# Forty score maxima moved from the opening of an attention block into the end of the phase ahead of it, and a last layer norm moved into the experts' block

## The chip, the core and the metric

The kernel runs on one NeuronCore of a Trainium2 chip. Its time is the device time of one execution in microseconds (us), and lower is better. The engines are TensorE (PE in the rows; PEld is its weight load), VectorE (DVE), ScalarE (ACT), GpSimd (POOL) and SyncE (SP, which here only issues transfers). They run side by side and meet at semaphores.

## What is computed

The reference is a layer of RWKV time mixing and channel mixing, followed by an attention layer with a mixture of experts. Each of the two is set between layer norms:

```python
x = x + _layernorm(_L0_attn_ref(_layernorm(x, axis=-1), ...))   # time mix, channel mix
x = x + _layernorm(_L0_ffn_ref(_layernorm(x, axis=-1), ...))    # attention, experts
...
def _L0_ffn_ref(x, ...):
    h = _layernorm(x, ln1_g, ln1_b)
    q = (h @ Wq).reshape(Bb, Ss, H, Dh)   # k and v likewise
    scores = jnp.einsum('bqhd,bkhd->bhqk', q, k) / jnp.sqrt(jnp.float32(Dh))
    attn = jax.nn.softmax(scores, axis=-1)
    ctx = jnp.einsum('bhqk,bkhd->bqhd', attn, v).reshape(Bb, Ss, Dd)
    x = x + ctx @ Wo
    m = _layernorm(x, ln2_g, ln2_b)
    probs = jax.nn.softmax(xt @ Wg, axis=-1)     # top 2 of 8 experts for each token
    h1 = jax.nn.gelu(jnp.einsum('td,edf->etf', xt, W1) + b1[:, None, :])
    ye = jnp.einsum('etf,efd->etd', h1, W2) + b2[:, None, :]
    return x + moe_out                           # the chosen ye, weighted
```

x is 2 x 2048 x 256 in float32. There are 16 heads of 16 columns and 8 experts of 1024 hidden columns.

## The kernel before

Five blocks run one after another, and a barrier of all engines stands between two of them: `rwkv_phase`, `attention_phase`, `route_phase`, `expert_phase`, `last_norm`. Each engine runs its instructions in the order in which the code writes them, and waits at counted semaphores.

**The first phase** (`rwkv_phase`) takes the 4096 tokens in N = 8 chunks of 512, in software-pipelined steps: in step i, chunk i+2 is normalised and projected, chunk i+1 goes through the time mix, chunk i through the channel mix, and chunk i-1 gets its queries, keys and values (`qk`, `values`). The steps called 6 and 7 below are `step(6)` and `step(7)`, and `last` follows them. Each has a chain from engine to engine. On PE, step 6 ends with `channel_mix_out(6)`, 32 matmuls with `ffn_wv` (64 in the rows, where each stands twice), and with `turn_n2(7)`. Step 7 has `channel_mix_in(7)`, `channel_mix_gate(7)`, `channel_mix_out(7)`, and then `qk(6)` and `values(6)`; `last` has `turn_n3(7)`, `qk(7)` and `values(7)`. DVE's `channel_mix_out(i)` reads PE's result of that name; POOL then adds the residual, and DVE normalises the chunk (`norm_x2`, `norm_n3`), which `turn_n3` waits for. `split` on DVE makes `rest`, out of which ACT and POOL make the lower parts of the queries and keys. They are kept as three bf16 parts each, and SP stores them in `scr_parts`.

**The attention** (`attention_phase`) goes through 32 windows of 512 queries and 4 heads. The maximum of the scores over all keys is subtracted by three extra rows of the score matmul: the negative maximum, in three bf16 parts, stands in rows of the query stack. So a window can begin only when its maxima are known. They are found by *jobs*, 32 for each window: PE multiplies 128 queries by 512 keys for two heads (two matmuls of 64 rows, L1020), and DVE takes the maxima of the result (L1114). The jobs of window w+1 run beside window w. The first 40 jobs (32 of window 0, 8 of window 1) have no window to run beside: `first_jobs` stands ahead of window 0. Ahead of these, SP and ACT load the first queries and keys (`first_loads`). POOL splits the maxima (L1152), PE turns them (L1029), ACT copies them, and SP writes them into the query stack (`neg_max`, L970). SP's queue also carries the experts' weights: `beside.start` issues W1, b1, b2 and half of W2 ahead of `neg_max(0)`.

**The experts** (`expert_phase`) work through 71 tiles of 128 slots. POOL gathers the rows of a tile (L1608) and adds the results back by an accumulating scatter (L1613). At the block's start SP loads `x1`, 4 MB in one transfer (L1601). **The last norm** is a block of its own: eight pieces of 512 tokens are loaded, normalised (statistics on DVE, the power on POOL, the scaling on ACT), added to `x1` on DVE (L1819) and stored.

## Time and profile before

| what | value |
|---|---|
| median of 3 runs | 2661.6 us (2660.59 to 2663.53) |
| the profiled execution, its own time | 2657.86 us |
| its span, first to last instruction | 2656.1 us |
| PE busy, over the span | 2405.0 us (91%) |
| DVE busy | 1875.6 us (71%) |
| ACT busy | 1726.9 us (65%) |
| POOL busy | 557.9 us (21%) |
| mean granted clock of TensorE | 0.951 of full speed |

The shares are means over blocks with different limits. In the page's forty slices PE is at 99999 through the attention and the experts and falls at the borders: around 580 us, where the first phase hands over to the attention, around 2000 us (routing) and at the end. Times in the rows are us from the span's start. A timeline row gives start, duration, engine, line, operation, result and operands, and how many instructions were merged; in brackets the idle time ahead of it and what ended that.

### The profile page before, as it was taken

The page shows a single profiled execution, that of the slowest core. Times are in us where ns is not written, and L with a number is a line of the kernel's source. Part 1 is how long each engine was busy: PE and PEld are TensorE (multiplying, and loading weights), DVE is VectorE, ACT ScalarE, POOL GpSimd, SP SyncE. Part 2 cuts the span into 40 slices and gives each one's busy share as a digit, 9 for nine tenths or more (in the row PEclk, how much of TensorE's full clock was granted, in tenths as well). Part 3 has the DMA queues.
Part 4 walks back from the last instruction along what each step waited for, and adds up shares of the span by engine and source line. Part 5 has one row for each costly group of instructions (what it writes and reads, how often), then busy time and mean ns, then how long its engine had stood idle before and what let it go on. Part 6 is the DMA issues. An engine that isn't in the chain of part 4 may idle for free. (4 is left out here: it accounts for less than half of the span.)

```text
span 2656.1 us, 51963 instructions
## 1 busy us (share of the span) xinstructions
PE 2405.0 (91%) x20034; PEld 1253.5 (47%) x20035; DVE 1875.6 (71%) x2485; ACT 1726.9 (65%) x3444; POOL 557.9 (21%) x513
## 2 busy tenths in 40 slices
PE   4699999855999999999999999999966799999993
PEld 2466666531222222222222222222235799999992
DVE  6678888428999999999999999999617422233324
ACT  5467777321888888888888888888831434433333
POOL 2123222122011110110111111101110144334443
PEclk8799999875999999999999999999987899999996
DMA  2022221138121212112212222112035222222224
GB/s 95 8 72 72 79 80 64 64 115 274 22 34 30 42 32 32 34 32 40 41 22 38 40 28 42 25 35 77 8 99 168 80 36 37 38 36 36 36 36 138
DMA packets 127907, 153.82 MB, mean 58 GB/s; under 512 B 26112, under 2 KB 104448, under 8 KB 127456
## 3 DMA queue, kind: packets, MB, share of 16 engines
q1 hardware_dynamic: 113184, 130.93, 19.1%
q0 software_dynamic: 13632, 18.62, 4.3%
q8 instruction: 133, 2.18, 0.4%
q10 hardware_dynamic: 896, 1.57, 0.2%
q14 instruction: 62, 0.51, 0.1%
HBM read 94.57 MB, written 55.84 MB: 57 GB/s over the span
## 5 line engine op out<-in xcount | busy, mean ns | idle before, releaser
L1114 DVE TENSOR_REDUCE part_max<-ps_scores 128x2 f32<-128x1024 f32 x1024 | 1205.0, 1220 | 117.1 <-PE ps_scores L1020 89.3
L1098 ACT ACTIVATE probs<-ps_scores_t 128x512 f32<-128x512 f32 x2048 | 1106.0, 596 | 188.7 <-PE ps_scores_t L1037 126.6
L1050 PE MATMUL ps_ctx<-probs,v_tiles 128*32 128x512 f32 x4096 | 533.4, 595 | 8.5 <-ACT probs L1098 7.3
L1037 PE MATMUL ps_scores_t<-expert_w 99*32 99x512 bf16 (+1 forms) x4096 | 318.1, 384 | 6.5 <-DMA expert_w<-neg_max_rows 6.3
L1037 PE MATMUL ps_scores_t<-q_stack,k_stack 99*32 99x512 bf16 (+1 forms) x4096 | 317.5, 383 | 5.2 <-ACT probs L1098 5.0
L1645 PEld LDWEIGHTS e_up<-e_xT,e_own 128*128 128x128 f32 x2272 | 267.0, 193 | 6.1 <-issue 2.6
L1645 PE MATMUL e_up<-e_xT,e_own 128*128 128x128 f32 x2272 | 267.6, 276 | 2.0 <-ACT e_xT L1683 2.0
L1683 ACT ACTIVATE e_xT<-e_xt,expert_vec 128x128 f32<-128x128 f32 x142 | 57.2, 453 | 319.8 <-PE e_xt L1635 319.8
L1657 PE MATMUL e_down<-expert_w,e_hT 128*128 x1136 | 256.8, 379 | 0.0
L1724 DVE TENSOR_TENSOR e_y_whole<-e_down,expert_b 128x256 f32<-128x256 f32 x71 | 30.1, 424 | 297.5 <-PE e_down L1657 297.5
L1020 PE MATMUL ps_scores<-expert_w 64*128 64x512 bf16 x1024 | 194.8, 404 | 41.0 <-DMA expert_w<-scr_parts 21.5
L1657 PEld LDWEIGHTS e_down<-expert_w,e_hT 128*128 128x128 f32 x1136 | 210.4, 190 | 25.7
L1037 PEld LDWEIGHTS ps_scores_t<-q_stack,k_stack 99*32 99x32 bf16 (+1 forms) x4096 | 95.1, 96 | 233.5 <-ACT probs L1098 148.2
L1037 PEld LDWEIGHTS ps_scores_t<-expert_w 99*32 99x32 bf16 (+1 forms) x4096 | 93.2, 96 | 230.6 <-ACT probs L1098 138.5
L1613 POOL DMA_INDIRECT scr_x_mid<-e_y,target x71 | 136.5, 1923 | 249.3 <-DVE e_y L1727 246.5
L1020 PE MATMUL ps_scores<-k_stack,q_stack 64*128 64x512 bf16 x1024 | 185.0, 386 | 0.0
L862 POOL TENSOR_TENSOR ctx_inv<-ctx_inv,ctx_minus_one 128x16 f32<-128x16 f32 x32 | 93.2, 2912 | 401.8 <-DMA ctx_inv<-ctx_sums 401.8
L1050 PEld LDWEIGHTS ps_ctx<-probs,v_tiles 128*32 128x32 f32 x4096 | 96.7, 108 | 144.1 <-ACT probs L1098 98.8
L1694 ACT ACTIVATE e_hT<-e_up,e_bias 128x128 f32<-128x128 f32 x568 | 154.1, 393 | 3.0 <-PE e_up L1645 2.9
L1020 PEld LDWEIGHTS ps_scores<-expert_w 64*128 64x128 bf16 x1024 | 48.1, 93 | 209.7 <-issue 110.0
L1152 POOL TENSOR_TENSOR neg_max_parts<-neg_max,neg_max_parts 128x16 bf16<-128x16 f32 x32 | 6.8, 214 | 593.1 <-DVE neg_max L1120 593.1
L662 PE MATMUL ps<-mixed,ffn_wk 128*128 128x512 f32 x256 | 114.7, 607 | 11.2 <-DVE mixed L270 11.2
(232 smaller groups left out, 2390.9 us busy)
## 6 DMA issues: line engine op xcount, KB each, us to landing
expert_w<-in_W SPq DMA_DIRECT2D x16, 1024.0 KB, 12.1
scr_parts<-qk_parts SPq DMA_DIRECT2D x8, 1536.0 KB, 7.1
expert_w<-scr_parts SPq DMA_DIRECT2D x76, 128.0 KB, 5.7
scr_v_aug<-v_aug SPq DMA_DIRECT2D x8, 1024.0 KB, 4.3
v_tiles<-scr_v_aug SPq DMA_DIRECT2D x32, 256.0 KB, 2.8
k_stack<-scr_parts SPq DMA_DIRECT2D x48, 128.0 KB, 5.2
q_stack<-scr_parts SPq DMA_DIRECT2D x48, 128.0 KB, 5.7
x_in<-in_x SPq DMA_DIRECT2D x8, 512.0 KB, 6.0
```

The costliest lines, as they stand in the source:

```text
L662: ins = pe.matmul(ps[:, bank, :], wt[:, d, o * P:(o + 1) * P], rhs(d), start=(d == 0), stop=(d == CH - 1))
L862: pool.tensor_tensor(self.inv[:], self.inv[:], self.mone[:], ALU.pow).then_inc(self.inverse, 1)
L1020: ins = pe.matmul(psM[:, n % 2, i, :], qst[par][lead(h), h, QW * qc + P * a:QW * qc + P * a + P], kst[par][lead(h), h, QW * c:QW * c + QW] ...
L1037: ins = pe.matmul(psS[c:c + COLS, n % 3, :], kst[par][all_rows(h), h, kt * P + c:kt * P + c + COLS], qst[par][all_rows(h), h, QW * qc:QW * ...
L1050: ins = pe.matmul(psC[32 * h:32 * h + 32, :], vt[:, kt, 32 * h:32 * h + 32], pb[kt % 2][:, h, :], start=(kt == 0), stop=(kt == KT - 1))
L1098: act.activation(pb[kt % 2][:, h, :], psS[:, ring(w, kt, h) % 3, :], ACT.Exp, scale=DH ** -0.5).then_inc(S("ring_read"), 1)
L1114: v.tensor_reduce(pmx[:, 2 * p:2 * p + 2, a, c], psM[:, n % 2], AX.X, ALU.max).then_inc(S("max_read"), 1)
L1613: pool.indirect_dma_start(scr["x_mid"], bass.IndirectOffsetOnAxis(ap=target[:, j:j + 1], axis=0), y[j % 2][:], None, compute_op=ALU.add).t ...
L1645: ins = pe.matmul(psU[par][:, f, :], own[par][:, d, f * P:(f + 1) * P], xT[:, d, :], start=(d == 0), stop=(d == CH - 1))
L1657: ins = pe.matmul(psD[par][:, 0:C], hT[par][:, f, :], w2[:, e, f, :], start=(f == 0), stop=(f == FT - 1))
L1683: ins = act.activation(xT[:, d, :], psX[:, d, :], ACT.Identity, scale=vec[:, VEC.index("ffn_ln2_g"), d:d + 1], bias=vec[:, VEC.index("ffn_ ...
L1694: ins = act.activation(hT[par][:, f, :], psU[par][:, f, :], ACT.Gelu_apprx_tanh, bias=bias[par][:, f:f + 1])
```

## The change

The first 40 jobs leave the attention block. A new class `AttentionHead` issues them in steps 6 and 7 and in `last` of the first phase, between the instructions that stand there; the job's two matmuls go into PSUM banks that are free at that place (`HEAD_BANK`). The attention block begins with window 0 at once. For this the first query and key stacks, which lie where the experts' W2 comes later, must be writable during the first phase, so the first phase's own tiles that are no longer read by then (`mixed`, `x_in`, `n1`, `k` and others) take that place, and the stacks are loaded over them in step 6. The last norm becomes a class `LastNorm` whose methods are called at the end of `expert_phase`, without a block of its own; its last piece is finished on DVE alone. The load of `x1` becomes eight pieces, each behind four turned tiles.

The places of the first phase's tiles, and SP's and POOL's parts of the first phase:

```diff
-def rwkv_phase(nc, x, vecs, w, out_scr):
+def rwkv_phase(nc, x, vecs, w, out_scr, w2, head):
...
+        mx = in_w2(0, 3, CH, CT)
+        xin = in_w2(3072, NQ, C)
+        n1 = in_w2(4096, NQ, C)
+        z, kk_, vv_ = (in_w2(n, CH, CT) for n in (5120, 6144, 7168))
+        exps = in_w2(8192, 4, CH, CT)
+        hid = in_w2(12288, HID // P, W)
...
                 def step(i, par):
+                    if i == N - 2:
+                        for n, count in (("parts_stored", 16 * N // B), ("proj", 6 * N), ("n1", N), ("h0", N)):
+                            sp.wait_ge(S(n), count)
+                        head.load_keys(sp)
...
+                            head.load_queries(sp)
                         sp.wait_ge(S("v_aug"), i)
...
+                    if i == N - 2:
+                        head.load_rest(sp)
...
+                head.store(sp)
...
+                        head.fill_ones(pool)
...
+                head.neg_max(pool)
```

DVE's part of the first phase:

```diff
-                def split(i):
+                def split(i, beside=()):
                     for m in range(4):
+                        head_maxima(beside[m:m + 1])
                         v.wait_ge(S("part0"), 4 * i + m + 1)
...
                 def last():
                     channel_mix_out(N - 1)
+                    head_maxima(range(24, 25))
...
                     stats_pair("4", X1)
+                    head_maxima(range(25, 26))
                     norm_n3(N - 1)
-                    split(N - 1)
+                    split(N - 1, range(26, 30))
+                    head_maxima(range(30, HEAD_JOBS))
...
+                    if i == N - 2:
+                        head_maxima(range(4))
+                    if i == N - 1:
+                        head_maxima(range(4, 24))
```

PE's part, in `channel_mix_out`, with the new functions for a job:

```diff
+                    if i == N - 2:
+                        def beside(n):
+                            if n == 16:
+                                pe.wait_ge(S("x1"), N)
+                                pe.wait_ge(head.loaded, 16 * 4 * len(LEAD))
+                            if n >= 16 and n % 4 == 0:
+                                head_scores(n // 4 - 4)
+                    elif i == N - 1:
+                        def beside(n):
+                            if n % 2 == 0:
+                                head_scores(8 + n // 2)
...
+def HEAD_BANK(n):
+
+    if 4 <= n < 24:
+        return (6, 2, 4)[(n - 4) % 3]
+    if 26 <= n < 30:
+        return (0, 6)[n % 2]
+    return 2 if n >= 30 and n % 2 == 0 else 6
...
+    def scores(self, pe, n, ps):
+        m, j = divmod(n, JOBS)
+        p, a, c = job_parts(j)
+        for i in range(2):
+            h = 2 * p + i
+            ins = pe.matmul(ps[:, i, :], self.qst[lead(h), h, QW * m + P * a:QW * m + P * a + P],
+                            self.kst[lead(h), h, QW * c:QW * c + QW], start=True, stop=True)
+        ins.then_inc(self.max_scores, 1)
...
+        v.tensor_reduce(self.pmx[:, 2 * p:2 * p + 2, a, c], ps, AX.X, ALU.max).then_inc(self.max_read, 1)
```

The attention block, SP and PE, and the two blocks behind it:

```diff
-                first_loads(sp, 0)
                 for c in range(4):
                     load_v(0, 0, c)
                 sp.wait_ge(S("consts"), 1)
                 beside.start(sp)
-                neg_max(0)
...
-                for n in first_jobs:
-                    job(n)
-                    if n == JOBS + PER_KT - 1:
-                        turn(0)
...
+                for n in range(NS):
+                    sp.wait_ge(S("x_turned"), 4 * n + 4)
+                    sp.dma_start(x1[:, NQ * n:NQ * n + NQ, :], rows[:, NQ * n:NQ * n + NQ, :]).then_inc(
+                        pre.x1_loaded, 16)
+                norm.load_and_store(sp, S("y_added"), 16 * NT)
...
+        for q in self.rows(last):
+            v.tensor_scalar(self.xm[:, q, :], self.xm[:, q, :], self.mv[:, q, 0:1], None, ALU.subtract)
+        residual(last - 1)
+        v.drain()
+        v.wait_ge(self.rstd, self.NS)
+        for q in self.rows(last):
+            ins = v.scalar_tensor_tensor(self.x1[:, q, :], self.xm[:, q, :], self.rs[:, q:q + 1], self.x1[:, q, :],
+                                         ALU.mult, ALU.add)
```

`fill_ones` is three memsets of 32 partitions of the stacks, `store` the four small transfers of the negative maxima. A job waits on PE for the release of its bank: `head_scores(n)` waits until DVE has read the last earlier job in the same bank.

On PE, `channel_mix_out(7)` stands in these rows before, with the steps around it (`ffn_wr` is the gate ahead of it, `q_w` is `qk(6)` behind it).

```order
L649 MATMUL ps<-ident,n 128x128 x8
L656 MATMUL ps<-ffn_wr,mixed 128x256 x8
L656 MATMUL ps<-ffn_wv,hidden 128x256 x32
L662 MATMUL ps<-hT,q_w 128x512 x4
L662 MATMUL ps<-hT,k_w 128x512 x4
```

With the change the same place reads so (L1000 are the jobs, two matmuls each; `expert_w2` is the place that the stacks and `hidden` now share). The pattern of the last two rows goes on through sixteen jobs.

```order
L688 MATMUL ps<-ident,n2 128x128 x8
L704 MATMUL ps<-ffn_wr,mixed2 128x256 x8
L1000 MATMUL ps<-expert_w2 128x512 x10
L704 MATMUL ps<-ffn_wv,expert_w2 128x256 x2
L1000 MATMUL ps<-expert_w2 128x512 x2
L704 MATMUL ps<-ffn_wv,expert_w2 128x256 x2
L1000 MATMUL ps<-expert_w2 128x512 x2
```

Four jobs and the first of the sixteen (ten matmuls) moved ahead of `channel_mix_out(7)`, and one job between each two of its matmuls.

On DVE, the end of the first phase stands so with the change, from `norm_n3(6)` in step 7 on (L1009 are the jobs' maxima; `sig<-sig,ps` is `channel_mix_out(7)`, `rest` is `split`). Rows without L1009 stand in the same order before.

```order
L287 TENSOR_SCALAR n<-X_tile,mean_var,rstd 128x256 x4
L1009 TENSOR_REDUCE head_part_max<-ps 128x2 x20
L356 TENSOR_TENSOR sig<-sig,ps 128x1024
L1009 TENSOR_REDUCE head_part_max<-ps 128x2
L268 BN_STATS stats<-sig 128x6 x4
```

Twenty reductions stand ahead of DVE's `channel_mix_out(7)`, and one between it and the statistics.

## Rows read from the trace of the kernel before

**Rows 1.** Timeline of POOL in the attention block: its first instruction, and a filling.

```profile
591.64 0.31 POOL L1849 MEMSET expert_zero_row<- 128x256 f32 x1 [12.44 <-POOLq L798]
...
600.75 3.50 POOL L1145 MEMSET expert_w<- 32x4096 bf16 x1
```

**Rows 2.** Timeline of PE: the attention's first jobs, and window 0's first scores.

```profile
598.43 1.04 PE L1020 MATMUL ps_scores<-expert_w 64*128 64x512 bf16 x4 [21.50 <-DMA expert_w<-scr_parts]
...
649.68 1.93 PE L1037 MATMUL ps_scores_t<-expert_w 99*32 99x512 bf16 x16 [6.34 <-DMA expert_w<-neg_max_rows]
```

**Rows 3.** Timeline of DVE: 32 of the 40 jobs.

```profile
599.16 36.29 DVE L1114 TENSOR_REDUCE part_max<-ps_scores 128x2 f32<-128x1024 f32 x32 [24.32 <-PE ps_scores L1020]
```

**Rows 4.** Stretches: us, busy time of each engine, granted clock, DMA share, GB/s.

```profile
524.00:530.00 6.00, 5.63 (x13) 4.54 (x14) 0.00 (x0) 0.31 (x1) 0.00 (x0) 0.50 0.00 0
600.00:640.00 40.00, 21.48 (x71) 3.77 (x71) 39.87 (x37) 1.54 (x2) 15.56 (x9) 0.50 1.04 345
```

**Rows 5.** Timeline of PE, first phase's end: channel_mix_out(6), channel_mix_out(7), qk(7).

```profile
477.90 13.98 PE L656 MATMUL ps<-ffn_wv,hidden 128*128 128x256 f32 x64
...
524.37 17.14 PE L656 MATMUL ps<-ffn_wv,hidden 128*128 128x256 f32 x64 [4.81 <-ACT hidden L622]
...
564.61 5.44 PE L662 MATMUL ps<-hT,q_w 128*128 128x512 f32 x8 [1.54 <-ACT hT L544]
```

**Rows 6.** Timeline of DVE, last steps of the first phase.

```profile
482.72 1.38 DVE L261 TENSOR_SCALAR n<-x,mean_var,rstd 128x256 f32<-128x256 f32 x4 [1.19 <-POOL rstd L189]
...
541.61 1.22 DVE L330 TENSOR_TENSOR sig<-sig,ps 128x1024 f32<-128x1024 f32 x1 [32.61 <-PE ps L656]
...
574.15 0.69 DVE L352 TENSOR_TENSOR rest<-ps,qk_parts 128x512 f32<-128x512 f32 x1 [1.03 <-ACT qk_parts L552]
```

**Rows 7.** Timeline of PE in window 2: two jobs, and what follows them.

```profile
728.34 0.74 PE L1020 MATMUL ps_scores<-expert_w 64*128 64x512 bf16 x4
729.00 0.62 PE L1037 MATMUL ps_scores_t<-expert_w 99*32 99x512 bf16 x8
```

**Rows 8.** Timeline of DVE and, below, of POOL near the program's start.

```profile
8.82 3.87 DVE L261 TENSOR_SCALAR n<-x_in,mean_var,rstd 128x256 f32<-128x256 f32 x4 [1.78 <-POOL rstd L194]
...
9.56 2.67 POOL L214 MEMSET scan<- 128x3078 f32 x1
```

**Rows 9.** Transfers, three stretches: count, KB each, median us from issue to landing.

```profile
scr_parts<-qk_parts SPq DMA_DIRECT2D x1, 1536.0 KB, 9.4
...
k_stack<-scr_parts SPq DMA_DIRECT2D x4, 128.0 KB, 7.0
...
e_x_slots<-scr_xn,token POOLq DMA_INDIRECT x71, 2.7
```

**Rows 10.** Timeline of SP: the first v tiles, the first negative maxima.

```profile
603.46 2.53 SPq L963 DMA_DIRECT2D v_tiles<-scr_v_aug  x4
...
641.48 3.25 SPq L970 DMA_DIRECT2D expert_w<-neg_max_rows  x4
```

**Rows 11.** Timeline of POOL: maxima of windows 1 and 2.

```profile
683.07 0.22 POOL L1152 TENSOR_TENSOR neg_max_parts<-neg_max,neg_max_parts 128x16 bf16<-128x16 f32 x1 [46.00 <-DVE neg_max L1120]
...
723.75 0.21 POOL L1152 TENSOR_TENSOR neg_max_parts<-neg_max,neg_max_parts 128x16 bf16<-128x16 f32 x1 [17.03 <-DVE neg_max L1120]
```

**Rows 12.** Timeline where the experts begin: POOL's first gather, PE's first transpose.

```profile
2081.48 1.74 POOL L1608 DMA_INDIRECT e_x_slots<-scr_xn,token  x1 [49.78 <-SPq L1598]
...
2090.72 0.69 PE L1635 MATMUL e_xt<-ident_f,e_x_slots 128*128 128x128 f32 x2 [11.85 <-DMA e_x_slots<-scr_xn,token]
```

**Rows 13.** Timeline of the end: last scatter, first loads, DVE's residuals.

```profile
2612.59 1.55 POOL L1613 DMA_INDIRECT scr_x_mid<-e_y,target  x1 [2.84 <-DMA scr_x_mid<-e_y,target]
2620.61 3.85 SPq L1775 DMA_DIRECT2D expert_w<-scr_x_mid  x8
...
2646.39 1.22 DVE L1819 TENSOR_TENSOR x_outer<-x_outer,expert_w 128x1024 f32<-128x1024 f32 x1
...
2651.92 1.23 DVE L1819 TENSOR_TENSOR x_outer<-x_outer,expert_w 128x1024 f32<-128x1024 f32 x1 [2.54 <-ACT expert_w L1799]
```

More of the change, by code:

```diff
@@ L1 @@
+import math
 from contextlib import ExitStack
@@ L185, in _ @@
                 pool.nop().then_inc(S("consts"), 1)
+                head.constants(pool)
                 def rstd(n, i):
@@ L368, in stats_x, with head_maxima @@
                     stats_pair("0", xin)
+                def head_maxima(jobs):
+                    for n in jobs:
+                        head.maxima(v, n, ps[:, HEAD_BANK(n):HEAD_BANK(n) + 2, :])
                 def first():
@@ L595, in last @@
                     h1_out(N - 1)
+                    head.copy_turned(act, ps[:, 4, :])
                 def step(i, par):
@@ L651, in transposes, with head_scores, tokens @@
                     return ins
-                def tokens(bank, lhs, rhs, n):
+                def head_scores(n):
+                    same = [m for m in range(n) if HEAD_BANK(m) == HEAD_BANK(n)]
+                    if same:
+                        pe.wait_ge(head.max_read, same[-1] + 1)
+                    head.scores(pe, n, ps[:, HEAD_BANK(n):HEAD_BANK(n) + 2, :])
+                def tokens(bank, lhs, rhs, n, beside=None):
                     for q in range(NQ):
                         for k in range(n):
+                            if beside:
+                                beside(n * q + k)
                             ins = pe.matmul(tok(bank)[:, q, :], lhs(k, q), rhs[:, k, :], start=(k == 0),
@@ L706, in qk @@
                             pe.wait_ge(S("rest"), 4 * i)
+                        if i == N - 2 and m == 0:
+                            pe.wait_ge(head.max_read, 24)
                         channels(QK[m], (qw, kw)[m // 2], m % 2, lambda d: hT[:, d, :]).then_inc(S("qk"), 1)
+                        if i == N - 2 and m == 0:
+                            head_scores(24)
+                        if i == N - 1 and m < 3:
+                            head_scores(27 + m)
                 def values(i):
@@ L763, in last @@
                     turn_n3(N - 1)
+                    pe.wait_ge(S("v_aug"), N - 1)
+                    head_scores(26)
                     qk(N - 1)
                     values(N - 1)
+                    pe.wait_ge(S("rest"), 4 * N - 2)
+                    for n in range(30, HEAD_JOBS):
+                        head_scores(n)
+                        if n == 36:
+                            pe.wait_ge(S("rest"), 4 * N)
+                            head.turn(pe, ps[:, 4, :])
                 def step(i, par):
@@ L864, in divide, with attention_phase @@
         pool.tensor_tensor(self.csb[:], self.csb[:], self.inv_rows[:], ALU.mult).then_inc(self.divided, 1)
-def attention_phase(nc, scr, beside, out):
+def attention_phase(nc, scr, beside, out, head):
     with ExitStack() as ctx:
@@ L1582, in expert_phase @@
         UNROLL = 4
+        NS = N // NQ
         assert (L - 2) % UNROLL == 0
@@ new lines, in __init__ @@
+        self.x1, self.x1_loaded = x1, x1_loaded
+        self.xm = space.rearrange("p e k c -> p (e k) c")[:, 0:N, :]
+        self.st = sb("stats", [P, N, 6])
+        self.mv = sb("mean_var", [P, N, 2])
+        self.rs = sb("rstd", [P, N])
+        self.nb = sb("minus_mean", [P, N])
+        self.mhalf = sb("minus_half", [P, NQ])
+        self.mone = sb("minus_one", [P, NQ])
+        self.xin = scr["x_mid"][0:B * T].rearrange("(p n) d -> p n d", p=P)
+        self.dst = out.rearrange("b t d -> (b t) d").rearrange("(p n) d -> p n d", p=P)
@@ new lines, in __init__, with part, rows, load_and_store @@
+        self.loaded = [nc.alloc_semaphore(f"c_loaded{n}") for n in range(self.NS)]
+        self.stats_done, self.rstd, self.shift, self.norm, self.done, self.stored = (
+            nc.alloc_semaphore("c_" + n) for n in ("stats", "rstd", "shift", "norm", "done", "stored"))
+    @staticmethod
+    def part(n):
+        return slice(NQ * n, NQ * n + NQ)
+    @staticmethod
+    def rows(n):
+        return range(NQ * n, NQ * n + NQ)
+    def load_and_store(self, sp, added, count):
+        sp.wait_ge(added, count)
+        for n in range(self.NS):
+            sp.dma_start(self.xm[:, self.part(n), :], self.xin[:, self.part(n), :]).then_inc(self.loaded[n], 16)
+        for n in range(self.NS):
+            sp.wait_ge(self.done, n + 1)
+            sp.dma_start(self.dst[:, self.part(n), :], self.x1[:, self.part(n), :]).then_inc(self.stored, 16)
+        sp.wait_ge(self.stored, 16 * self.NS)
@@ new lines, in deviations @@
+    def deviations(self, pool):
+        pool.memset(self.mhalf[:], -0.5)
+        pool.memset(self.mone[:], -1.0)
+        pool.drain()
+        for n in range(self.NS):
+            at = self.part(n)
+            pool.wait_ge(self.stats_done, n + 1)
+            pool.tensor_tensor(self.rs[:, at], self.rs[:, at], self.mhalf[:], ALU.pow).then_inc(self.rstd, 1)
+            if n < self.NS - 1:
+                pool.drain()
+                pool.tensor_tensor(self.nb[:, at], self.mv[:, at, 0], self.rs[:, at], ALU.mult)
+                pool.drain()
+                pool.tensor_tensor(self.nb[:, at], self.nb[:, at], self.mone[:], ALU.mult).then_inc(self.shift, 1)
```

351 lines of the change are left out of this document (185 added, 166 removed).

## Prediction

> **What bounds the kernel now.** I looked first at the page's slices for the places where no engine is full, then at the timeline of each engine there. One such place is where the attention begins. Its block opens at 591.64 [rows 1], but window 0's first scores stand at 649.68 [rows 2]. In these 58.0 us PE first waits 21.5 us for queries and keys. Then DVE reduces, 32 jobs in 36.29 us, or 1.13 each [rows 3], and PE waits for it. At last PE waits 6.34 us for the negative maxima, which stand in SP's queue behind the weights [rows 2]. While this goes on TensorE is at a granted clock of 0.50, the lower of its two levels (1.2 of 2.4 GHz), and the transfers are full at 345 GB/s [rows 4]. So the jobs, and not PE's work, hold these 58 us.
>
> The change puts the jobs into the last steps of the first phase, where a chain from PE to DVE, POOL and ACT and back sets the end. PE's row there is `channel_mix_out(7)`, 17.14 us where the same work takes 13.98 in step 6 [rows 5]: its first 6 us are at 0.50 [rows 4]. Beside it DVE stands idle for 32.61 us [rows 6]. That is the room.
>
> **The change, part by part.**
>
> *The block's opening.* It loses 58.0 us. First scores can't stand at the barrier itself; the lower bound is 0, and the first hand-over of the old jobs (PE at 598.43, DVE at 599.16 [rows 2, 3]) took 0.7. I take 0.7.
>
> *Step 6, jobs 0 to 3.* On a busy PE two jobs take 0.66 us from their start to that of the next work [rows 7], so one job is 0.33 and four are 1.3. All four use one bank, so PE must wait for each reduction; but four matmuls of `ffn_wv` (4/32 of 13.98, 1.75 us) lie between two jobs, and with the job's own 0.33 they cover a full hand-over of 0.73 + 1.13. The four reductions lie in DVE's idle time ahead of its `channel_mix_out(6)`. POOL's three fillings of 3.50 [rows 1] come just ahead, beside DVE's `norm_n2(7)`. Such a normalisation took 3.87 beside a memset [rows 8] and 1.38 without one [rows 6]: up to 2.5 later for DVE, of which job 0's place in the second half of `channel_mix_out(6)` covers a part. I add 0.8 (bounds 0 and 2.5). Step 6: 2.1. SP issues 24 loads of 128 KB in this step, ahead of stores that nobody waits for soon. The queries are the late ones; they follow the store of `h1`. A load lands in at most 7.0 us under full queues [rows 9], and PE asks for them half way through `channel_mix_out(6)`, 7 us after its start. Bounds 0 and 4; I take 0.
>
> *Step 7, jobs 4 to 23.* Four of them go into PE's idle 4.81 us ahead of `channel_mix_out(7)` [rows 5] and cost nothing. Sixteen go between its matmuls: 16 x 0.33 = 5.3. With 13.98 of its own it would take 19.3 at the upper level, 2.1 more than now. If the low stretch of 6 us stays, 3.2 more. DVE needs 16 x 1.13 = 18.1 and keeps up. I take 4.0 (bounds 2.1 and 5.4), and half a hand-over, 0.6, because DVE's own `channel_mix_out(7)` now follows the last reduction. Its followers are POOL's `x2`, `norm_x2` and `norm_n3(7)`, and through that `qk(7)`: all of the phase's rest comes later by this sum.
>
> *Last step.* Job 24 lies beside POOL's residual, job 25 beside POOL's power, job 26 in the wait for `qk(7)`; nothing for them. Jobs 27 to 29 stand between DVE's subtractions of `split(7)`, where DVE has 1.03 us between two [rows 6] and a job needs 1.13, and PE's `qk(7)` is longer by 3 x 0.33. I take 1.0. Jobs 30 to 39 are 10 x 1.13 = 11.3 us behind `values(7)`. They lie beside the last store of `scr_parts`, which needs 9.4 us to land [rows 9] and holds the barrier now. With the four small stores of the maxima in the queue behind it I take 0.5 (bounds 0 and 3). The first phase ends 2.1 + 4.0 + 0.6 + 1.0 + 0.5 = 8.2 us later.
>
> *Window 1.* This is where a stall goes. SP's queue now opens with the v tiles, then the experts' weights, then eight query and key loads for the next unit, and only then the maxima of window 1. Before, the span from the issue of the v tiles (603.46 [rows 10]) to the landing of the maxima behind the weights (649.68 [rows 2]) was 46.2 us. I take off 3 for the head's own loads that were still queued, and add 5 for the eight loads ahead (7.0 to land under full queues [rows 9]): the maxima land 48 us after the block opens. Window 1 wants them earlier. A window takes 40.7 us (683.07 to 723.75 [rows 11]), the first one by my estimate 0.6 more because it starts at the low clock, so PE is ready for window 1 at 0.7 + 41.3 = 42. The stall is 6 us, and as the stall ahead of window 0 was about as long I add 1.0 for a cold start: 7.0. Bounds: 0, if the queue is through in time, and 17, if the maxima land 58 us after the opening, as they do now.
>
> *The experts.* POOL's first gather is issued at 2081.48 for 1.74 us, and PE gets its rows at 2090.72 [rows 12], with the 4 MB of `x1` on the way. A gather lands 2.7 us after its issue [rows 9]; counted from the issue's end that is 2085.9, a gain of 4.8, and from its start 6.5. I take 5.5. The pieces of `x1` come later, each behind four tiles, beside gathers that are issued ahead of need.
>
> *The end.* The last scatter is issued until 2614.14 and, as the one before, lands 2.84 later, at 2617.0. The loads now start then and not at 2620.61 [rows 13]: 3.6. Of the last piece, DVE's end was 2653.15. With the change, behind `residual(5)` at 2647.61 come four subtractions (1.4, as in [rows 6]), `residual(6)` (1.22) and four combined operations (1.4): 2651.6, so 1.5 less. POOL's power is ready by then. Together 5.1.
>
> **Sum**: 58.0 - 0.7 - 8.2 - 7.0 + 5.5 + 5.1 = 52.7 us less. The profiled execution took 2657.86 us, so it would take 2605.2. The median of the runs shown is 3.7 above the profiled one, and 2661.6 - 52.7 gives **2609**.
>
> **Rivals.**
>
> *No stall at window 1.* The transfers have fewer bytes ahead of them (the head's loads are gone) and the block opens with an empty queue. Then the 7.0 are not lost: 2602. For it: without the head's loads the queue may reach its full rate at once. Against it: the 46.2 us above. Chance 0.18.
>
> *The loads are the bound of the opening.* The 345 GB/s [rows 4] say that the queue was full all that time, and jobs and loads ran side by side; what I call the jobs' time may be the loads' time. Then window 1's maxima land 58 us after the opening, and 10 more are lost: 2619. Against it: PE's 21.5 us of waiting lay ahead of the weights. Chance 0.10.
>
> *The clock stays low.* PE's stream is cut into short pieces with waits between. In the old jobs, with PE busy 21.48 of 40 us, the clock was 0.50 throughout [rows 4]. If `channel_mix_out(7)` runs at that level, it takes 2 x 13.98 and 16 jobs of 0.52 (two in 1.04 [rows 2]), 36 us, which is 15 above the 21.1 in my sum: 2624. Against it: between the new jobs PE has work of its own, 0.87 us for each, and waits little. Chance 0.10. The Trainium skill has a page for it ("TensorE: Matmul & The Clock Gate", section "A second HAM failure mode: psum-queue depth-cycling"): cycling through PSUM banks makes PE idle in small pieces, and the clock goes back and forth between its levels. By that rule the low stretch would not end inside `channel_mix_out(7)`, and the time would be this rival's; no stretch of this trace shows jobs between other matmuls in that phase.
>
> *The first gather is slow by itself*, and `x1` had no part in it. Then 5.5 are not won: 2614. Chance 0.07.
>
> *The other side: jobs in the chain.* The chain at the phase's end needs PE and DVE in turn. If each job costs it a full hand-over, 0.73 from PE's start to DVE's [rows 2, 3] and 1.13 on DVE, 40 jobs cost 74 us instead of 8.2, and the kernel takes 2675, slower by 13. It decides from (52.7 + 8.2) / 40 = 1.5 us for a job. Against it: DVE's 32.61 us of idle [rows 6], in which half of the jobs lie. Chance 0.03.
>
> **How the numbers follow.** My forecast, 2604 to 2614, has 0.50; what is left, 0.02, are smaller mixtures. The range reaches from 2596 (no stall, low ends of the first phase's costs) to 2621 (the loads as bound, and a little more); it leaves out the clock's rival, the slower one and a remainder. About 0.2%, 5.3 us here, is what a measurement of this kernel can tell from no change. All cases but the slower one are faster by much more than that: faster 0.96, same 0.01, slower 0.03.
>
> **What would show it.** In the profile of the changed kernel: PE's `channel_mix_out(7)` with its jobs takes 20 to 23 us; the first phase's barrier is 5 to 11 us later; scores begin within 1 us behind it; a wait of PE for the negative maxima of some 6 us stands ahead of window 1, and none ahead of window 2; the first gather is waited for 5 us less; the last loads start at once when the last scatter has landed. Wrong would be: waits of PE for DVE between the jobs of more than 0.3 us each, a clock of 0.50 through step 7, PE waiting for the first queries in `channel_mix_out(6)`, or v tiles that come late in window 0.

## The result, and the profile after

The changed kernel takes 2622.5 us (median of 4 runs, 2619.1 to 2623.5) against 2661.1 us of the kernel before beside it: a ratio of 0.9852, 95% interval 0.9836 to 0.9867. It is faster, by 38.6 us and not by the 52.7 of the forecast; 2622.5 lies 1.5 us above the range. The profiled executions differ by 34.5 us (spans 2656.1 and 2621.6): that of before is 3.2 below its median, that of after 0.8 above. The places below are compared in these two.

Timeline of the changed kernel, in order of time; the columns are those of the timelines ahead of the prediction, and matmuls are counted as in the rows, where each of the code's f32 matmuls stands twice. First the step with jobs 0 to 3:

```profile
478.31 7.07 PE L704 MATMUL ps<-ffn_wv,expert_w 128*128 128x256 f32 x32
483.12 11.19 DVE L287 TENSOR_SCALAR n<-x,mean_var,rstd 128x256 f32<-128x256 f32 x4 [1.19 <-POOL rstd L209]
483.15 3.51 POOL L990 MEMSET expert_w<- 32x4096 bf16 x1
485.63 1.99 PE L704 MATMUL ps<-ffn_wv,expert_w 128*128 128x256 f32 x8
486.69 3.56 POOL L991 MEMSET expert_w<- 32x4096 bf16 x1
490.20 3.64 POOL L992 MEMSET expert_w<- 32x4096 bf16 x1
494.24 1.21 DVE L1009 TENSOR_REDUCE head_part_max<-ps 128x2 f32<-128x1024 f32 x1
495.50 0.61 PE L1000 MATMUL ps<-expert_w 64*128 64x512 bf16 x2 [7.88 <-DVE head_part_max L1009]
496.04 3.78 PE L704 MATMUL ps<-ffn_wv,expert_w 128*128 128x256 f32 x8
504.40 1.04 PE L688 MATMUL ps<-ident,n 128*128 128x128 f32 x8
...
537.79 0.51 PE L1000 MATMUL ps<-expert_w 64*128 64x512 bf16 x2 [2.77 <-ACT expert_w L661]
...
543.49 0.39 PE L1000 MATMUL ps<-expert_w 64*128 64x512 bf16 x2
543.81 1.13 PE L704 MATMUL ps<-ffn_wv,expert_w 128*128 128x256 f32 x4
544.87 0.39 PE L1000 MATMUL ps<-expert_w 64*128 64x512 bf16 x2
...
561.66 1.21 DVE L356 TENSOR_TENSOR sig<-sig,ps 128x1024 f32<-128x1024 f32 x1
...
615.07 0.32 POOL L2018 MEMSET expert_zero_row<- 128x256 f32 x1 [11.18 <-POOLq L885]
615.11 1.47 PE L1214 MATMUL ps_scores_t<-expert_w 99*32 99x512 bf16 x12 [4.92 <-PEq L885]
650.72 0.22 POOL L1016 TENSOR_TENSOR head_neg_max_parts<-head_neg_max,head_neg_max_parts 128x16 bf16<-128x16 f32 x1 [24.17 <-DVE head_neg_max L1290]
656.08 2.98 SPq L1155 DMA_DIRECT2D expert_w<-head_neg_max_rows  x4
698.32 0.21 POOL L1016 TENSOR_TENSOR head_neg_max_parts<-head_neg_max,head_neg_max_parts 128x16 bf16<-128x16 f32 x1 [17.54 <-DVE head_neg_max L1290]
...
2058.80 1.74 POOL L1765 DMA_INDIRECT e_x_slots<-scr_xn,token  x1 [50.27 <-POOLq L1405]
2062.42 0.69 PE L1792 MATMUL e_xt<-ident_f,e_x_slots 128*128 128x128 f32 x2 [6.22 <-DMA e_x_slots<-scr_xn,token]
...
2583.53 1.55 POOL L1770 DMA_INDIRECT scr_x_mid<-e_y,target  x1 [2.99 <-DMA scr_x_mid<-e_y,target]
```

The reader is to see four things. **VectorE's normalisation of chunk 7 takes 11.19 us where it took 1.38** [rows 6], and ends 0.5 us behind the last of GpSimd's three fillings (L990 to L992) beside it. Job 0's reduction follows at 494.24, TensorE has waited 7.88 us for it, and its next eight matmuls take 3.78 us, at the lower clock (0.50 from 495.50 to 499.80), where eight of them took 1.99 ahead of the wait. **The block opens at 615.07** instead of 591.64 [rows 1], 23.4 later; forecast were 8.2. **Scores begin at 615.11**, 0.04 behind the opening. **The windows**: maxima of window 1 come 35.65 us after the opening (before 33.39 after the first scores, [rows 2, 11]), those of window 2 47.60 after these (before 40.68 [rows 11]).

What TensorE waits for between 600 and 800 us, from the view of waits (us in total, times, longest), and for the first gather:

```profile
PE ps_scores_t L1214 <- DMA expert_w<-head_neg_max_rows: 5.4, 1, 5.4
...
PE e_xt L1792 <- DMA e_x_slots<-scr_xn,token: 6.2, 1, 6.2
```

The sum, forecast against the two profiles:

| term | forecast | measured |
|---|---|---|
| block's opening to first scores | -57.3 | -58.0 |
| step 6 | +2.1 | +12.3 |
| step 7 | +4.6 | +7.4 |
| last step to the barrier | +1.5 | +3.4 |
| window 0 slower | 0.6, left out of the sum | +2.2 |
| window 1's wait, cold start in it | +7.0 | +6.9 |
| first gather | -5.5 | -5.6 |
| end | -5.1 | -5.4 |
| sum | -52.7 | -36.8 |

The three rows of the first phase stand by what is late where: PE's `turn_n2(7)` at 504.40 by 12.7 (0.4 of it already at 478.31; before it stood at 491.72, below), VectorE's reading of `channel_mix_out(7)` at 561.66 by 20.05 [rows 6], the block by 23.4. The gather's row is the time from the first issue on POOL to the second (10.21 before, 4.59 after), the end's that from the last scatter's issue to the end of the span (43.5 and 38.1). That row of the kernel before:

```profile
491.72 1.04 PE L649 MATMUL ps<-ident,n 128*128 128x128 f32 x8
```

The measured sum is 2.3 us more than the 34.5 that were gained. These were lost outside its rows: 0.4 ahead of step 6, 0.5 from window 2's maxima to window 31's and 2.2 from these to the first gather (178.6 us where it was 176.4), less 0.8 that the experts' tiles gave back. Why the last window and the routing took longer stays open.

### The profile page after: what moved, and what is told of

The parts are those of the page before. It is cut to its first block and busy times, and to the rows that moved or that the text cites. A ratio compares the mean times of both kernels' runs of the same rounds, so it can differ in the third digit from the quotient of the medians.

```text
span 2621.6 us, 51944 instructions
## 1 busy us (share of the span) xinstructions
PE 2405.4 (92%) x20034; PEld 1251.0 (48%) x20035; DVE 1889.1 (72%) x2492; ACT 1726.0 (66%) x3440; POOL 557.2 (21%) x511
## 5 line engine op out<-in xcount | busy, mean ns | idle before, releaser
L1284 DVE TENSOR_REDUCE head_part_max<-ps_scores 128x2 f32<-128x1024 f32 x984 | 1160.2, 1222 | 100.3 <-PE ps_scores L1197 73.1
L1840 ACT ACTIVATE e_xT<-e_xt,expert_vec 128x128 f32<-128x128 f32 x142 | 57.3, 454 | 312.7 <-PE e_xt L1792 312.7
L1197 PE MATMUL ps_scores<-expert_w 64*128 64x512 bf16 x944 | 171.1, 388 | 0.1
L1197 PEld LDWEIGHTS ps_scores<-k_stack,q_stack 64*128 64x128 bf16 x1024 | 47.7, 92 | 162.0 <-issue 95.1
L1016 POOL TENSOR_TENSOR head_neg_max_parts<-head_neg_max,head_neg_max_parts 128x16 bf16<-128x16 f32 x32 | 6.8, 214 | 549.2 <-DVE head_neg_max L1290 548.4
```

What stands on the lines that cost most here:

```text
L1197: ins = pe.matmul(psM[:, n % 2, i, :], qst[par][lead(h), h, QW * qc + P * a:QW * qc + P * a + P], kst[par][lead(h), h, QW * c:QW * c + QW] ...
L1284: v.tensor_reduce(pmx[:, 2 * p:2 * p + 2, a, c], psM[:, n % 2], AX.X, ALU.max).then_inc(S("max_read"), 1)
L1840: ins = act.activation(xT[:, d, :], psX[:, d, :], ACT.Identity, scale=vec[:, VEC.index("ffn_ln2_g"), d:d + 1], bias=vec[:, VEC.index("ffn_ ...
```

## The experiments

All are changes of the changed kernel but `last_norm_only`; medians are of 4 or 5 runs, and each set of them had its own runs of the kernel before beside it (medians 2659.6 to 2661.6).

### Where the fillings stand

`ones_after_n3`:

```diff
-                    if i == N - 2:
+                    if i == N - 1:
                         for n, count in (("proj", 6 * N), ...):
                             pool.wait_ge(S(n), count)
+                        pool.wait_ge(S("n3"), N - 1)
                         head.fill_ones(pool)
```

> The changed kernel with one edit: GpSimd's three fillings of the constant rows stand behind norm_n3(6) in the first phase's last step instead of beside norm_n2(7) one step earlier. Theory (the fillings hold VectorE's normalise back, everything else in step 6 follows from that): norm_n2(7) takes 1.38 us again instead of 11.19, job 0 is reduced near 486, turn_n2(7) stands near 493.5 instead of 504.4, the attention block opens 10 to 11 us earlier, near 604.5, and the median falls from 2622.5 to 2610-2614. Rival (the jobs' hand-overs between TensorE and VectorE inside channel_mix_out(6), with the low clock behind them, are what costs): the normalise is short but turn_n2(7) stays behind 500, the block opens behind 611, median 2618-2623.

`ones_in_24_pieces`:

```diff
-        pool.memset(self.kst[96:128, 0::2], 1.0)
...
+        for t in range(0, T, 256):
+            pool.memset(self.kst[96:128, 0::2, t:t + 256], 1.0)
...
```

> The changed kernel with one edit: the three fillings stay where they are, beside norm_n2(7), but each is issued as eight instructions of an eighth of the columns (24 in all, about 0.45 us each by 3.5 us for a whole one). Theory (a SBUF-to-SBUF instruction of VectorE waits for the end of the GpSimd instruction that runs, and gets in between two): norm_n2(7)'s four instructions take 0.35 us and up to 0.5 us of waiting each, 1.9 to 3.6 us together, end near 486, the block opens near 606-608, median 2612-2616. Rival (VectorE is held for as long as GpSimd has fillings to do, or the two share a bandwidth so that only the sum of the bytes counts): the four end near 494 as before, the block opens near 615, median 2620-2624.

`norm_other_form`:

```diff
+                        if n == "2" and i == N - 1:
+                            ins = v.scalar_tensor_tensor(dst[:, q, :], src[:, q, :], mv[n][:, q, 0:1],
+                                      r[:, q:q + 1].to_broadcast([P, C]), ALU.subtract, ALU.mult)
+                            continue
                         ins = v.tensor_scalar(dst[:, q, :], src[:, q, :], mv[n][:, q, 0:1], r[:, q:q + 1], ...
```

> The changed kernel with the fillings where they were, beside norm_n2(7), whole; norm_n2(7) alone is written with another instruction, a scalar_tensor_tensor whose second tensor is the deviation's reciprocal spread over the columns, in place of a tensor_scalar. Theory (only some of VectorE's instructions wait for a running filling, tensor_scalar among them; the residual's tensor_tensor and the mixes, of which the trace shows none beside a filling, need not): the four take about 0.35 to 0.4 us each again, 1.4 to 1.7 together, the block opens 10 to 11 us earlier, median 2610-2614. Rival (each instruction of VectorE that goes from SBUF to SBUF waits, whatever its form): 11 us for the four, median 2620-2624.

| run | median us | ratio to before, 95% | `norm_n2(7)` us | block opens |
|---|---|---|---|---|
| changed kernel | 2622.5 | 0.9836-0.9867 | 11.19 | 615.07 |
| ones_after_n3 | 2612.2 | 0.9806-0.9835 | 1.38 | 604.35 |
| ones_in_24_pieces | 2613.9 | 0.9812-0.9839 | 2.53 | 605.60 |
| norm_other_form | 2610.9 | 0.9803-0.9830 | 1.67 | 604.44 |

The view of one line gives least, median and longest duration in ns of the four instructions; first the changed kernel:

```profile
L287 DVE TENSOR_SCALAR n<-x,mean_var,rstd x4: 396/3673/3683, 483.1 to 493.9; 128x256 f32<-128x256 f32 x4
```

and with the fillings in pieces, and then that run's timeline:

```profile
L287 DVE TENSOR_SCALAR n<-x,mean_var,rstd x4: 686/688/699, 484.0 to 485.8; 128x256 f32<-128x256 f32 x4
```

```profile
483.99 2.53 DVE L287 TENSOR_SCALAR n<-x,mean_var,rstd 128x256 f32<-128x256 f32 x4 [1.19 <-POOL rstd L209]
484.02 0.52 POOL L991 MEMSET expert_w<- 32x512 bf16 x1
484.58 0.57 POOL L992 MEMSET expert_w<- 32x512 bf16 x1
485.10 0.66 POOL L993 MEMSET expert_w<- 32x512 bf16 x1
```

Of the four instructions one takes 396 ns and the others some 3.67 us, one filling each: such an instruction of VectorE gets in only between two of GpSimd's. With pieces of 0.52 us each takes 0.69, and GpSimd's pieces grow a little too (0.57, 0.66). The bytes are the same, so it is no shared bandwidth. The other form of the instruction doesn't wait for a filling's end: its four take 0.48 us each (least 478, longest 486 ns), all beside the first whole filling.

```profile
482.79 1.67 DVE L288 SCALAR_TENSOR_TENSOR n<-x,mean_var,rstd 128x256 f32<-128x256 f32 x4 [1.19 <-POOL rstd L209]
482.82 3.51 POOL L994 MEMSET expert_w<- 32x4096 bf16 x1
493.88 1.04 PE L692 MATMUL ps<-ident,n 128*128 128x128 f32 x8
```

TensorE's next step then starts at 493.88, as with late fillings (493.81). So the fillings cost 10.2 us of step 6: the 12.3, less the 2.1 that are left with late fillings (493.81 against 491.72 before). The medians fall by 8.6 to 11.6, or by 7.1 to 10.5 when each is set against the kernel before that ran beside it.

The 2.1 that are left are the four jobs alone, 0.52 each. That they equal the forecast's 2.1 is luck: of the forecast's, 0.8 was for the fillings and only 1.3, or 0.33 each, for the jobs.

The Trainium skill has the rule ("SBUF — State Buffer", section "Who interferes with whom"): a `tensor_scalar` of VectorE in its two-port mode and a GpSimd instruction exclude each other for a whole instruction, whoever starts second waits, and VectorE's reductions never take part. An instruction of VectorE with two inputs from SBUF is held up, by the Trainium skill's same section, only by GpSimd instructions that read SBUF, and not by one that only writes it, as a memset does. By that rule the trace agrees in all three: the 3.67 us, the form without a wait, and the old reductions of 1.13 us that ran beside fillings of 3.50 unharmed [rows 1, 3]. No row names the mode or shows who started first (the first of the four stands 0.03 us ahead of the filling that it waits for), and as the old reductions read PSUM, the trace alone doesn't tell whether their form or their source spared them.

### The stall at window 1

`w2_behind_window1`:

```diff
-        self.load_w2(sp, range(4, E_))       # the end of ExpertLoads.start
...
                     for qc in range(3):
+                        if u == 0 and qc == 1:
+                            beside.load_w2(sp, range(4, E_))
```

> The changed kernel with one edit: the four loads of the upper half of W2 (4 MB) are issued behind the store of window 1's maxima instead of at the attention block's start. Theory (the store of the maxima lands late because it is queued behind the loads): TensorE's wait of 5.4 us for it falls below 1 us, the turn of window 2's maxima comes 5 to 7 us earlier, median 2615-2618. Rival 1 (the reductions of window 1's maxima or their turn are late, whatever the loads do): the wait stays above 4 us, median 2621-2624. Rival 2 (the loads stand in SyncE's row ahead of window 0's output now, and window 2's maxima land late instead): a new wait of 3 us or more at window 2, median 2619-2625.

Measured: 2615.3 us (0.9807 to 0.9834), and in its timeline:

```profile
650.59 0.22 POOL L1016 TENSOR_TENSOR head_neg_max_parts<-head_neg_max,head_neg_max_parts 128x16 bf16<-128x16 f32 x1 [24.16 <-DVE head_neg_max L1292]
653.63 2.98 SPq L1155 DMA_DIRECT2D expert_w<-head_neg_max_rows  x4
691.25 0.22 POOL L1016 TENSOR_TENSOR head_neg_max_parts<-head_neg_max,head_neg_max_parts 128x16 bf16<-128x16 f32 x1 [9.41 <-DVE head_neg_max L1292]
```

TensorE shows no wait for the maxima any more, and those of window 2 come 40.66 us behind those of window 1 instead of 47.60. The store is issued 2.4 us earlier (653.63, 656.08) and lands at once; most of the 6.9 was its landing behind 4 MB in queues that moved 361 GB/s over the block's first 41 us. The loads now stand ahead of window 0's output in SyncE's row, and no wait comes of it.

### The last layernorm's part

`last_norm_only` is the kernel before with that part alone; the other two put the residual's load back to the block's start, in pieces and whole:

```diff
                 for n in range(NS):
-                    sp.wait_ge(S("x_turned"), 4 * n + 4)         # residual_at_once
                     sp.dma_start(x1[:, NQ * n:NQ * n + NQ, :], rows[:, NQ * n:NQ * n + NQ, :]).then_inc(...
...
+                sp.dma_start(x1[:], rows).then_inc(pre.x1_loaded, 16)   # residual_in_one, in the loop's place
```

> The kernel before with the last layernorm's part of the change alone (in the experts' block, the residual loaded in eight pieces behind the first gathers). Theory: the experts' first gather is waited for 6.2 us instead of 11.85, and the end is shorter by 5.4 us, so 11-12 us less than before: ratio near 0.9957, median 2648-2652. Rival (the first gather is as slow without the residual's load beside it): only the end's 5.4 us, median 2654-2657.

> The changed kernel with the residual's eight pieces issued at the experts' block's start, one behind the other, without waiting for tiles to be turned. Theory (the load beside it is what made the first gather late): the first gather is waited for 11 to 12 us instead of 6.2, the second comes 5 us later, median 2627-2629. Rival (the gather was late before for another reason, such as code that is fetched at the block's start): the wait stays near 6.2, median 2621-2624.

> The changed kernel with the residual in one transfer at the experts' block's start, as the kernel before has it. With eight pieces at the start the first gather was waited for 9.4 us, against 6.2 with late pieces and 11.85 before. Theory (the rest of the difference is the size of one transfer in the queues ahead of the gather): a wait of 11 to 12.5 us, and 10 us from the first gather's issue to the second's, median 2626-2630. Rival (the rest came from something else at the block's start, which this change has moved): 9 to 10 us, median 2623.5-2626.

Medians 2649.6 (0.9940 to 0.9967), 2624.6 and 2628.9. The waits of TensorE for the first gather, a run each in this order:

```profile
PE e_xt L1640 <- DMA e_x_slots<-scr_xn,token: 6.2, 1, 6.2
```

```profile
PE e_xt L1791 <- DMA e_x_slots<-scr_xn,token: 9.4, 1, 9.4
```

```profile
PE e_xt L1789 <- DMA e_x_slots<-scr_xn,token: 12.0, 1, 12.0
```

The part alone gives its 10 us. The gather's lateness was the residual's load: 6.2 us without it, 12.0 with it in one transfer. My theory for the pieces at the start (11 to 12) was off: they make the wait 9.4, and their median lies above the rival's range (to 2624) and below the theory's (from 2627). So the eight transfers at the start cost about half of what the one does.

### The price of a job, and the versions built on it

`ones_late_w2_late` is the two edits above together, and the next four are made on it.

> The two earlier edits together: the fillings behind norm_n3(6), and the upper half of W2 behind the store of window 1's maxima. Theory (the held normalise and the stall at window 1 are two separate losses): the block opens near 604.4 and window 1 has no wait for its maxima, so the gains of 10.7 and 7.1 add up, median 2602-2607. Rival (they share something, so that the second gain is mostly in the first): median 2609-2612.

It takes 2604.9 us (0.9774 to 0.9801), so the two losses are separate and add up. `jobs_in_pairs`, `no_jobs_in_step7` and `pe_kept_busy`:

```diff
-                            if n % 2 == 0:
+                            if n % 4 == 0:
                                 head_scores(8 + n // 2)
+                                head_scores(9 + n // 2)          # jobs_in_pairs
...
-                        def beside(n): ...
+                        beside = None                            # no_jobs_in_step7
...
+                        if n >= 36:                              # pe_kept_busy
+                            for _ in range(22 if n == HEAD_JOBS - 1 else 2):
+                                pe.matmul(ps[:, 5, :], head.qst[lead(0), 0, 0:P], head.kst[lead(0), 0, 0:QW], ...
```

> The two edits together, and the sixteen jobs of channel_mix_out(7) issued two by two ahead of every eight matmuls instead of one by one ahead of every four. Theory (a job between these matmuls costs 0.51 us and not 0.33, of which 0.19 is paid at each change from the jobs' bf16 matmuls back to f32 ones): eight changes less, channel_mix_out(7) with its jobs 1.5 us shorter than the 23.7 us of the run with the late fillings, median 1 to 2 us lower. Rival (the price is VectorE's 1.23 us a reduction and 0.16 between two, which TensorE waits for): 16 times 1.39 stay, no change or up to 1.5 us longer, as the bank of a pair's second job is free later.

> The two edits together, without the sixteen jobs of channel_mix_out(7): neither their matmuls nor their reductions are made, and the maxima of half of window 0's queries stand at a constant instead. Theory (0.51 us a job): channel_mix_out(7) falls from 23.7 us to 16-17 us, the block opens 7 to 8 us earlier, median 7 to 8 us lower. Rival (0.33 a job as I had it, the rest being the clock, which comes back with the jobs gone or not): 4 to 5.5 us lower.

> The two edits together, and TensorE given matmuls whose result nobody reads: two behind each of the last four jobs and 22 behind the last, until about the barrier. Theory (window 0 loses 2.2 us because TensorE has stood idle before it and starts at a granted clock of 0.50): the clock is near 1.00 from the opening on, the turn of window 1's maxima comes 35.3 us or less after the opening instead of 37.5, median 2 us lower. Rival (window 0 is slow because of the loads beside it): the turn stays at 37.5, and the time is the same or up to 1 us longer.

Timelines of the runs with both edits alone, with pairs, and without these jobs:

```profile
528.35 0.50 PE L1001 MATMUL ps<-expert_w 64*128 64x512 bf16 x2 [2.77 <-ACT expert_w L662]
...
552.45 1.95 PE L711 MATMUL ps<-hT,q_w 128*128 128x512 f32 x4 [0.35 <-DVE head_part_max L1010]
```

```profile
526.04 1.04 PE L1002 MATMUL ps<-expert_w 64*128 64x512 bf16 x4 [2.77 <-ACT expert_w L662]
...
532.36 0.61 PE L1002 MATMUL ps<-expert_w 64*128 64x512 bf16 x4
532.90 1.99 PE L705 MATMUL ps<-ffn_wv,expert_w 128*128 128x256 f32 x8
534.83 0.60 PE L1002 MATMUL ps<-expert_w 64*128 64x512 bf16 x4
...
530.33 17.13 DVE L1011 TENSOR_REDUCE head_part_max<-ps 128x2 f32<-128x1024 f32 x14 [1.28 <-PE ps L1002]
547.61 1.96 PE L711 MATMUL ps<-hT,q_w 128*128 128x512 f32 x4 [0.41 <-DVE head_part_max L1011]
```

```profile
528.39 15.77 PE L705 MATMUL ps<-ffn_wv,expert_w 128*128 128x256 f32 x64 [2.77 <-ACT expert_w L662]
544.00 1.88 PE L711 MATMUL ps<-hT,q_w 128*128 128x512 f32 x4
```

Without its sixteen jobs `channel_mix_out(7)` takes 15.6 us to the next work and with them 24.1: 0.53 each, where I had 0.33. The median falls by 6.3, to 2598.7 (a version that leaves work out), less than the theory's 7 to 8 and more than the rival's 4 to 5.5; the opening comes 7.6 earlier. In the changed kernel's rows above a job and four matmuls take 1.38 us (543.49 to 544.87); four matmuls alone are 0.87 (13.98 us by 16, [rows 5]), so 0.51 are the job's. Is it VectorE's pace, 1.23 for a reduction and 0.16 of idle time, that sets these 1.38? Step 6 says no. There, with late fillings, VectorE is idle for 1.02 us or more ahead of each reduction:

```profile
487.60 1.23 DVE L1010 TENSOR_REDUCE head_part_max<-ps 128x2 f32<-128x1024 f32 x1 [1.02 <-PE ps L1001]
```

A job and eight matmuls take 2.25 us, and eight matmuls alone 1.75, so the job again costs 0.50. In pairs, 2.47 for two jobs and eight matmuls, a job costs 0.36. So part of the price is paid at each change between the jobs' matmuls and those of `ffn_wv`; my 0.33 came from two jobs among bf16 matmuls [rows 7]. The two kinds differ in type (bf16, f32), in rows (64, 128) and in columns (512, 256), and no run separates which of these the change is paid for. Pairs save 2.5 us of `channel_mix_out(7)`, and the median is 2602.5 (0.9766 to 0.9792), 2.5 lower, though the runs of the two overlap (2600.6 to 2605.6 and 2604.1 to 2607.3). There VectorE's reductions stand without a gap, fourteen in 17.13 us, so VectorE's pace is the bound in pairs and larger groups would bring nothing.

`pe_kept_busy` is slower, 2610.1 us (0.9795 to 0.9822), by more than either theory said. Its windows, with the granted clock ahead of the share and rate of the transfers:

```profile
598.00:601.80 3.80, 3.80 (x13) 1.54 (x13) 3.69 (x4) 0.26 (x1) 0.00 (x0) 0.50 1.03 357
601.80:611.40 9.60, 9.60 (x23) 3.11 (x21) 1.45 (x2) 0.00 (x0) 0.00 (x0) 0.50 0.19 64
```

The clock had fallen before the added matmuls began and stayed at 0.50 through all of them, though TensorE was busy for the whole 9.6 us. They held the barrier, and the block opened 7.2 us later. So TensorE did not enter window 0 at the higher clock, which was the point.

Whether window 0's 2.2 us come from the low clock at its start or from the loads beside it, the runs show in part all the same. Window 0 (from the opening to window 1's maxima), with the granted clock and the transfers' rate over its first 41 us:

| run | window 0, us | clock | GB/s |
|---|---|---|---|
| before (from the first scores) | 33.39 | 0.95 | 18 |
| changed kernel | 35.65 | 0.90 | 361 |
| w2_behind_window1 | 35.66 | 0.90 | 284 |
| ones_late_w2_late | 35.66 | 0.90 | 284 |
| jobs_in_pairs | 34.69 | 0.93 | 284 |
| pe_kept_busy | 34.25 | 0.94 | 284 |

At one clock the rate makes no difference (361 or 284 GB/s), and at one rate the window is shorter the higher its clock. So at least 1.4 of window 0's 2.2 us go with the low clock at its start, and not with how many bytes come in beside it; the other 0.8 are not taken apart.

Last, the maxima turned earlier in the version with pairs:

```diff
-                        if n == 36:
+                        if n == 33:
```

> The run with late fillings, late W2 and jobs in pairs, and window 0's maxima turned behind job 33 instead of job 36. Theory (the store of the maxima, 4.6 us of issue behind the turn, ends last ahead of the barrier): the turn stands 2.7 us earlier, the block opens 2 to 2.7 us earlier against the last subtraction, median 2599-2601. Rival (the store of scr_parts or VectorE's last reductions end last, 1 us or less behind): the block opens at most 1 us earlier, median 2601-2604.

```profile
592.87 0.27 PE L1033 MATMUL ps<-head_ident_bf,head_neg_max_parts 128*128 128x128 bf16 x1 [1.31 <-POOL head_neg_max_parts L1024]
593.50 6.65 SPq L976 DMA_DIRECT2D expert_w<-head_neg_max_rows  x4
603.91 0.32 POOL L2022 MEMSET expert_zero_row<- 128x256 f32 x1 [11.19 <-POOLq L887]
```

The turn is 11.0 us ahead of the opening and not 8.3 (593.31 and 601.65 with pairs alone), the store's issue takes 6.65 us where it took 4.57, and the median is 2601.7 (2600.2 to 2602.4). The opening stays 18.3 us behind the start of VectorE's last subtraction, as with pairs alone: the rival holds, the turn is not what ends last.

## Why the forecast was too low, point by point

The step that failed is one sentence of step 6: of the three fillings beside `norm_n2(7)`, "I add 0.8 (bounds 0 and 2.5)". It cost 10.2. The bound came from one normalisation beside one memset, 3.87 for 1.38 [rows 8]. That row shows what happens once: of its four instructions three took some 0.40 us and one 2.90, beside the memset of 2.67. Here three fillings stood in a row, with an opening for a single instruction between two, and the normalisation had four. It lost 9.8, and behind it came TensorE's 7.88 us wait and the low clock, which the forecast had only in step 7.

**The price of a job** was the second miss: 0.51 and not 0.33, which is 0.8 for the four of step 6 and 2.9 for the sixteen of step 7, which missed 2.8 in all (0.7 more were lost ahead of `channel_mix_out(7)`, and the half hand-over of 0.6 did not come; these about cancel). The mechanism was as forecast: four jobs cost nothing in TensorE's gap, VectorE keeps up with an idle 0.16 us a job, and TensorE shows no wait between the jobs and 0.35 behind the last.

**The last step**'s 1.5 was 3.4. By the two timelines, 1.1 are lost up to `norm_n3(7)` (580.81, before 559.67), where the forecast had nothing: `qk(6)`, with job 24 in it, comes later, and GpSimd's part of `split(6)` and its power, which `norm_n3(7)` waits for, with it. 1.5 are lost from there to VectorE's last subtraction (596.78, before 574.15 [rows 6]; forecast 1.0) and 0.8 from there to the barrier (0.5). What ends last ahead of the barrier stays open, but for the turn, which doesn't.

**Window 1's wait** (7.0 forecast, 6.9) came as worked out: TensorE was ready 43.5 us after the opening and the maxima landed at 48.9, where the forecast had 42 and 48. But the forecast counted window 0's own 0.6 as making the wait shorter and never as a loss, and **window 0** was 2.2 slower. **The gather** (5.5, 5.6) and **the end** (5.1, 5.4) came as worked out too; four runs show the causes of window 1's wait and of the gather's, and that of the end was not tested by itself.

Of the rivals, none is the cause, though the time lies between those of "the loads are the bound" (2619) and "the clock stays low" (2624). The loads delayed window 1 by what was forecast and no more. The clock was at its lower level for some 4 us at the start of `channel_mix_out(7)` and at full speed through the rest of it, as the changed kernel's windows show in the third number from the end (granted clock, then the share and rate of the transfers):

```profile
537.80:542.00 4.20, 4.20 (x12) 2.25 (x12) 2.50 (x3) 0.00 (x0) 0.00 (x0) 0.59 0.00 0
542.00:561.50 19.50, 19.50 (x85) 10.83 (x84) 17.03 (x15) 0.00 (x0) 0.00 (x0) 1.00 0.00 1
```

The rule of the Trainium skill that the prediction named ("TensorE: Matmul & The Clock Gate", section "A second HAM failure mode: psum-queue depth-cycling") has TensorE idle in small pieces as it cycles through PSUM banks, and the clock going back and forth. The trace shows neither here: no wait between the jobs, and 1.00 from 542.00 on. That by this rule the clock would stay down through the whole of `channel_mix_out(7)` was the prediction's own reading.

One reading of a row was off without effect: the 7.0 us of [rows 9], taken as the most that a load needs to land, is a median of four. TensorE shows no wait for the queries in `channel_mix_out(6)`.

## What to carry to other kernels

Before an instruction of GpSimd is put into a gap, ask which instructions of VectorE run beside it and in what form, and look at their durations one by one and not at the sum of a row: a long filling makes each `tensor_scalar` from SBUF to SBUF wait for its end, so several of them wait for as many fillings. Fill in short pieces, beside reductions from PSUM, or write VectorE's instruction in a form that doesn't wait; here any of the three was worth some 10 us of the critical chain. When a small job is put between others, take its price from rows in which the neighbours are of the same type and shape.

With late fillings, half of W2 loaded late and jobs in pairs, the kernel takes 2602.5 us, 20 less than the change as it was made.

## What the runs showed of the hardware

- A `tensor_scalar` from SBUF to SBUF beside memsets of GpSimd waits for the one that runs: an instruction of 0.40 us took 3.67 beside memsets of 3.5, and 0.69 beside memsets of 0.52. A `scalar_tensor_tensor` with the same operands and a spread column took 0.48 beside the memsets of 3.5.
- TensorE's clock stayed at 0.50 through 22 back-to-back matmuls of 512 bf16 columns on 64 rows, 9.6 us in which it was never idle.
- Window 0 took 35.65 us at a mean granted clock of 0.90, beside transfers of 361 GB/s as beside 284, and 34.25 at 0.94 beside 284.
- Two bf16 matmuls of 64 rows between f32 ones of 128 rows cost 0.51 us; four of them 0.72, where VectorE's pace was the bound.
- One transfer of 4 MB ahead of a gather delayed it by 5.8 us, the same bytes in eight transfers by 3.2.
